# Layer 2 of a four-layer convolution block: PSUM operands on VectorE for statistics and query products, none of those products on GpSimd, value sums in two banks

**Profiler page.** How to read it: one execution, slowest core, us unless ns; L and a number is a source line. 1 busy time by engine, 2 the same in 40 slices (tenths; PEclk the granted TensorE clock), 3 DMA queues, 4 the chain that set the end, 5 groups by cost and what they waited for, 6 DMA issues and landing times.

```text
span 148.7 us, 3357 instructions; the slowest of 8 cores (146.9 to 148.7 us)
## 1 busy us (share of the span) xinstructions
PE 128.0 (86%) x1398; PEld 68.5 (46%) x1398; DVE 89.2 (60%) x204; ACT 71.5 (48%) x143; POOL 33.6 (23%) x48
## 2 busy tenths in 40 slices
PE   5996798997959598999998779999898899778791
PEld 3553576664414344444438655333435466132250
DVE  5379923267751267686846532938565943797951
ACT  3537850155281759685835275712103605954400
POOL 8528600000000000000004301600582103970300
PEclk9999999999999999999999999999999999999999
DMA  5899810000000000000000000000000000164001
GB/s 124 223 284 315 289 38 4 0 4 4 0 0 4 0 0 0 0 0 0 4 0 4 0 4 0 0 0 4 0 0 0 2 4 0 50 115 109 4 0 54
DMA packets 4510, 6.13 MB, mean 41 GB/s; under 512 B 768, under 2 KB 3344, under 8 KB 4496
## 3 DMA queue, kind: packets, MB, share of 16 engines
q1 hardware_dynamic: 4320, 5.91, 14.1%
q10 hardware_dynamic: 176, 0.02, 0.1%
HBM read 5.52 MB, written 0.40 MB: 40 GB/s over the span
## 4 chain that ended last, share of the span: by engine, by line
PE 56%; DVE 24%; ACT 7%; issue 4%; DMA 4%; SPq 2%; POOL 1%; DVEq 0%; ACTq 0%
PE psum L698 22%; DVE reached L1268 4%; PE psum L516 4%; PE psum L522 3%; DVE near_products L1202 3%; PE psum L903 3%; PE psum L763 2%; DMA weighted<-scratch 2%; PE psum L636 2%; PE psum L528 2%; DMA qk_weights<-qk 2%; PE psum L852 2%; SPq L422 1%; POOL weighted L485 1%; DVE weighted L1238 1%
## 5 line engine op out<-in xcount | busy, mean ns | idle before, releaser
L698 PE MATMUL psum<-keys_and_wv_then_pairs,w_w 128*64 128x392 f32 (+4 forms) x144 | 25.6, 506 | 2.1 <-DVE keys_and_wv_then_pairs L1128 1.5
L698 PEld LDWEIGHTS psum<-keys_and_wv_then_pairs,w_w 128*64 128x64 f32 x144 | 11.6, 135 | 15.8 <-issue 12.9
L903 PE MATMUL psum<-reached,act_tables 128*32 128x392 f16 (+2 forms) x288 | 14.4, 308 | 3.3 <-DVE reached L1268 3.2
L461 POOL COPY map_c<-keys_and_wv_then_pairs 32x392 f32<-32x392 f32 (+1 forms) x8 | 3.0, 370 | 63.0 <-DVE keys_and_wv_then_pairs L1157 62.6
L528 PE MATMUL psum<-idle_zeros 128*128 128x256 bf16 x91 | 14.5, 296 | 1.0 <-DVE table_warmer L989 1.0
L698 PE MATMUL psum<-keys_and_wv_then_pairs,w_dw 128*64 128x336 f32 (+2 forms) x48 | 8.6, 506 | 2.9 <-DVE keys_and_wv_then_pairs L1121 1.8
L528 PEld LDWEIGHTS psum<-idle_zeros 128*128 128x128 bf16 x91 | 8.3, 105 | 5.7 <-issue 3.1
L903 PEld LDWEIGHTS psum<-reached,act_tables 128*32 128x32 f16 x288 | 5.7, 95 | 9.9 <-DVE reached L1268 5.9
L1507 ACT ACTIVATE argument<-psum,vectors 128x392 f16<-128x392 f32 (+2 forms) x6 | 3.0, 532 | 14.8 <-PE psum L873 8.5
L495 POOL TENSOR_SCALAR above_first_break<-argument 128x392 f16<-128x392 f16 (+2 forms) x6 | 7.0, 1185 | 12.7 <-ACT argument L1507 12.7
L1136 DVE TENSOR_SCALAR keys_and_wv_then_pairs<-psum,vectors 64x392 f32<-64x392 f32 (+5 forms) x15 | 8.2, 547 | 2.2 <-PE psum L698 2.1
(11 more groups left out here) (195 smaller groups left out, 235.3 us busy)
## 6 DMA issues: line engine op xcount, KB each, us to landing
weighted<-scratch SPq DMA_DIRECT2D x8, 98.0 KB, 3.0
w_l<-pack_l SPq DMA_DIRECT2D x1, 576.0 KB, 10.0
w_dw<-pack_dw SPq DMA_DIRECT2D x2, 256.0 KB, 8.6
w_gate<-pack_gate SPq DMA_DIRECT2D x1, 464.0 KB, 8.2
x_windows<-xw SPq DMA_DIRECT2D x2, 196.0 KB, 3.0
x_parity<-xp SPq DMA_DIRECT2D x1, 392.0 KB, 4.8
near_products<-xq SPq DMA_DIRECT2D x1, 392.0 KB, 7.1
w_w<-pack_w SPq DMA_DIRECT2D x2, 192.0 KB, 8.6
```

The lines of the kernel that those rows point to most:

```text
L698: mm = nc.tensor.matmul(psum[MAIN[h], bk, 0:n * SIDE], w[:, x, h, :], maps[h][:, span(h, first, n, entries), x:x + SIDE], start=(x == 0 an ...
L903: mm = nc.tensor.matmul(psum[32 * j:32 * j + 32, bk, 0:n], tab[:, coef, s, :], masks[:, u % 2, s, j, 0:n], start=(s == 0), stop=(coef == 0 ...
```

**Timings so far.**

| | before |
|---|---|
| time, median of 3 (lowest to highest) | 150.77 us (150.62 to 151.09) |
| the profiled execution: its time | 150.82 us |
| its span on the slowest core (all cores) | 148.7 us (146.9 to 148.7) |
| TensorE busy | 128.0 us, 86% |
| VectorE busy | 89.2 us, 60% |
| ScalarE busy | 71.5 us, 48% |
| GpSimd busy | 33.6 us, 23% |
| granted TensorE clock of that core | 1.0 of full |
| chain that ended last | PE 56%, DVE 24%, ACT 7%, issue 4%, DMA 4% |

**Task.**

```python
def layer2(x):
    residual = x
    out = conv2d(x, conv1_w, conv1_b, PAD)              # 3x3, 32 channels
    mu = mean(out, axis=(2, 3)); var = var(out, axis=(2, 3))
    out = (out - mu) * rsqrt(var + EPS)
    x = where(out >= 0, out, 0.2 * out)
    out1 = conv2d(x, conv2_w, conv2_b, PAD)
    mask = sigmoid(conv2d(x, mask_w, mask_b, PAD))
    xm = x * mask
    q, k, v = conv1x1(xm, q_w, q_b), conv1x1(pad(xm), k_w, k_b), conv1x1(pad(xm), v_w, v_b)
    sims = [sum(q * k[shifted by i, j], axis=channel) for i in range(3) for j in range(3)]
    attn = softmax(stack(sims), axis=-1)
    out2 = sum(attn[n] * v[shifted by n] for n in range(9))
    return residual + out1 * mask + (1 - mask) * out2
```

**Change tried.** The statistics read conv1's PSUM banks on VectorE, without the bias, and ScalarE copies each chunk out afterwards; the bias is added to the mean. VectorE normalises the first chunk in place of ScalarE. The two query chunks go to one PSUM bank and are not copied out; all nine products are VectorE operations that add the bias and multiply, reading PSUM. Each value matmul is split in two, for 8 and 7 rows, into two banks, and each half of the mixed map waits for its own bank alone.

```diff
@@ -79,18 +79,17 @@
 YROWS = MROWS + 1
 MASK_CHUNKS = [(0, MROWS // 2), (MROWS // 2, MROWS // 2)]
 Q_CHUNKS = [(0, MROWS // 2), (MROWS // 2, XROWS - MROWS // 2)]
-Q_BANKS, FIRST_COPY_BANKS = [2, 6], [0, 3]
+Q_BANK, FIRST_COPY_BANKS = 2, [0, 3]
 Y_CHUNKS = [(0, MROWS // 2 + 1), (MROWS // 2 + 1, YROWS - MROWS // 2 - 1)]
 
 TAPS = 9
 NBLK = 3 * HALF
 NBLKS = XW // NBLK
 PIECES = 3
-POOL_TAPS = [3, 6]
 TAP_ORDER = [4, 3, 5, 1, 7, 0, 2, 6, 8]
 PAIRED = [3, 5, 7]
 V_ORDER = [0, 1, 3, 5, 8, 7]
-SPREAD_BANKS = [3, 4, 5, 7]
+SPREAD_BANKS, VALUE_BANKS = [3, 4, 5, 7], [6, 0]
 SPREADS_BEFORE = [[4], [5], [6, 7, 8], [], [], []]
 SLOPE = 0.2
 EPS = 1e-5
@@ -287,7 +286,6 @@
 
         shifts = [(0, 1), (1, 0), (1, 1)]
         xvar = [sb(f"shifted_{n}", [128, XROWS + a, HALF + c]) for n, (a, c) in enumerate(shifts)]
-        qmap = sb("near_query", [128, XW])
         prod = sb("near_products", [128, TAPS, XW])
 
         early = prod[:, :, :].rearrange("p t n -> p (t n)")
@@ -308,7 +306,7 @@
         plain = sb("masked_plain_and_residual", [128, XW])
 
 
-        mixed = qmap
+        mixed = sb("mixed", [128, XW])
         x5 = sb("layer3_input", [128, XW])
         x4 = sb("layer3_out", [128, CW])
         both = sb("layer3_sums", [128, CW])
@@ -388,7 +386,7 @@
             x_main x_next0 x_next1 x_edge x_banks seed_act seed_dve l1_c1 hid_act hid_dve l1_c2 x_act x_dve xr_copy
             c1_mm y0_ready bn bn_agg mom tot_mm norm_step sd z_ready y_ready
             mask_mm mask_act xm_ready unmask
-            q_mm q_ready var_mm var_ready prod_ready prod_pool near_mm near_raw near_in near_max near_sub near_exp near_sum near_rec
+            q_mm var_mm var_ready prod_ready near_mm near_raw near_in near_max near_sub near_exp near_sum near_rec
             near_split    near_lo nt_mm nt_ev c2_mm c2_act plain_a plain_ready
             bc_mm wv_ready pair_ready v_mm mixed
             h_mm xh_ready scr0 scr1 rep_in0 rep_in1 rep_mm rep_act rep_dve mask_set sign_set above a_mm t1_ready b_mm t3_ready c_mm f_ready
@@ -466,12 +464,6 @@
             pool.wait_ge(S["mask_act"], 2)
             nc.gpsimd.tensor_scalar(unmask[:, :], mask[:, 0:XW], -1.0, 1.0, ALU.mult, ALU.add
                                     ).then_inc(S["unmask"], 1)
-
-            pool.wait_ge(S["q_ready"], len(Q_CHUNKS))
-            for n in POOL_TAPS:
-                pool.wait_ge(S["var_ready"], copies_needed(TAP_ORDER[n]))
-                nc.gpsimd.tensor_tensor(rows(prod[:, n, :]), rows(qmap[:, :]), neighbour(TAP_ORDER[n]), ALU.mult
-                                        ).then_inc(S["prod_pool"], 1)
 
             pool.wait_ge(S["c2_act"], 1)
             nc.gpsimd.tensor_tensor(plain[:, :], plain[:, :], mask[:, 0:XW], ALU.mult).then_inc(S["plain_a"], 1)
@@ -767,6 +759,7 @@
                 mm.then_inc(S["c1_mm"], 1)
             idle(5, 3)
             pe.wait_ge(S["mom"], 2)
+            pe.wait_ge(S["y0_ready"], C1_BANKS.index(7) + 1)
             nc.tensor.matmul(psum[:, 7, 0:2], W["avg"], moments[:, :], start=True, stop=True).then_inc(S["tot_mm"], 1)
 
 
@@ -792,8 +785,8 @@
 
             for k, (r0, nr) in enumerate(Q_CHUNKS):
                 pe.wait_ge(S["xm_ready"], k + 1)
-                nc.tensor.matmul(psum[:, Q_BANKS[k], 0:nr * HALF], qk2[:, :], inner(PA, r0, nr), start=True, stop=True
-                                 ).then_inc(S["q_mm"], 1)
+                nc.tensor.matmul(psum[:, Q_BANK, cols(r0, nr)], qk2[:, :], inner(PA, r0, nr), start=True, stop=True,
+                                 skip_group_check=True).then_inc(S["q_mm"], 1)
                 shifted_copy(0, r0, nr, FIRST_COPY_BANKS[k])
             for n in (1, 2):
                 shifted_copy(n, 0, XROWS + shifts[n][0], 3 + n)
@@ -804,10 +797,7 @@
                                  sel_kb[:, :], inner(PA, 0, XROWS), start=True, stop=False, skip_group_check=True)
             for n, t in enumerate(TAP_ORDER):
                 u, i = divmod(t, 3)
-                if n in POOL_TAPS:
-                    pe.wait_ge(S["prod_pool"], POOL_TAPS.index(n) + 1)
-                else:
-                    pe.wait_ge(S["prod_ready"], n + 1 - sum(m < n for m in POOL_TAPS))
+                pe.wait_ge(S["prod_ready"], n + 1)
                 last = all(s % 3 != i for s in TAP_ORDER[n + 1:])
                 mm = nc.tensor.matmul(psum[32 * i:32 * i + 32, 7, 0:XW], sel[:, u, :], prod[:, n, :], start=False,
                                       stop=last, skip_group_check=True)
@@ -849,8 +839,10 @@
                     pe.wait_ge(S["pair_ready"], PAIRED.index(n) + 1)
                 else:
                     pe.wait_ge(S["wv_ready"], n + 1)
-                nc.tensor.matmul(psum[:, 6, 0:XW], W["v"], weighted[:, n, :], start=(n == V_ORDER[0]),
-                                 stop=(n == V_ORDER[-1]), skip_group_check=True).then_inc(S["v_mm"], 1)
+                for k, (r0, nr) in enumerate(D_CHUNKS):
+                    nc.tensor.matmul(psum[:, VALUE_BANKS[k], 0:nr * HALF], W["v"], weighted[:, n, cols(r0, nr)],
+                                     start=(n == V_ORDER[0]), stop=(n == V_ORDER[-1]), skip_group_check=True
+                                     ).then_inc(S["v_mm"], 1)
 
             for n in range(len(SPREAD_BANKS)):
                 spread(n)
@@ -1161,8 +1153,8 @@
 
 
             for k, (r0, nr) in enumerate(C1_CHUNKS):
-                dve.wait_ge(S["y0_ready"], k + 1)
-                nc.vector.bn_stats(stats[:, k, :], UA[:, cols(r0, nr)]).then_inc(S["bn"], 1)
+                dve.wait_ge(S["c1_mm"], k + 1)
+                nc.vector.bn_stats(stats[:, k, :], psum[:, C1_BANKS[k], 0:nr * HALF]).then_inc(S["bn"], 1)
             dve.wait_ge(S["bn"], len(C1_CHUNKS))
             nc.vector.bn_aggr(norm[:, 0:2], stats[:, :, :].rearrange("p k s -> p (k s)")).then_inc(S["bn_agg"], 1)
             dve.wait_ge(S["bn_agg"], 1)
@@ -1177,13 +1169,21 @@
                                            ).then_inc(S["norm_step"], 1)
             dve.wait_ge(S["norm_step"], 2)
             nc.vector.tensor_scalar(var, neg_var, -1.0, EPS, ALU.mult, ALU.add).then_inc(S["norm_step"], 1)
+            nc.vector.tensor_tensor(mean, mean, vcol("c1b"), ALU.add).then_inc(S["norm_step"], 1)
             dve.wait_ge(S["sd"], 1)
             nc.vector.reciprocal(rstd, sd).then_inc(S["norm_step"], 1)
-            dve.wait_ge(S["norm_step"], 4)
+            dve.wait_ge(S["norm_step"], 5)
             nc.vector.scalar_tensor_tensor(nbias, mean, -1.0, rstd, ALU.mult, ALU.mult).then_inc(S["norm_step"], 1)
+            dve.wait_ge(S["norm_step"], 6)
+            dve.wait_ge(S["y0_ready"], len(C1_CHUNKS))
+            z = UA[:, cols(*Y_CHUNKS[0])]
+            nc.vector.tensor_scalar(z, z, rstd, nbias, ALU.mult, ALU.add).then_inc(S["norm_step"], 1)
 
             for k, (r0, nr) in enumerate(Y_CHUNKS):
-                dve.wait_ge(S["z_ready"], k + 1)
+                if k == 0:
+                    dve.wait_ge(S["norm_step"], 7)
+                else:
+                    dve.wait_ge(S["z_ready"], k)
                 z = rows(UA[:, cols(r0, nr)])
                 nc.vector.scalar_tensor_tensor(inner(PB, r0, nr), z, SLOPE, z, ALU.mult, ALU.max
                                                ).then_inc(S["y_ready"], 1)
@@ -1194,13 +1194,13 @@
                                         ).then_inc(S["xm_ready"], 1)
 
 
-            dve.wait_ge(S["q_ready"], len(Q_CHUNKS))
+            dve.wait_ge(S["prep_done"], 1)
+            dve.wait_ge(S["q_mm"], len(Q_CHUNKS))
             for n, t in enumerate(TAP_ORDER):
-                if n not in POOL_TAPS:
-                    if copies_needed(t):
-                        dve.wait_ge(S["var_ready"], copies_needed(t))
-                    nc.vector.tensor_tensor(rows(prod[:, n, :]), rows(qmap[:, :]), neighbour(t), ALU.mult
-                                            ).then_inc(S["prod_ready"], 1)
+                if copies_needed(t):
+                    dve.wait_ge(S["var_ready"], copies_needed(t))
+                nc.vector.scalar_tensor_tensor(rows(prod[:, n, :]), rows(psum[:, Q_BANK, 0:XW]), V2[:, 8:9],
+                                               neighbour(t), ALU.add, ALU.mult).then_inc(S["prod_ready"], 1)
 
             scores_in = psum[0:NBLK, 0, 0:NBLKS * 96].rearrange("p (n i w) -> p n i w", i=3, w=32)[:, :, :, 0:12]
             scores_in = scores_in.rearrange("p n i (u j) -> p n j u i", u=3)
@@ -1237,11 +1237,11 @@
                 spread_out = psum[:, SPREAD_BANKS[n % len(SPREAD_BANKS)], 0:XW]
                 nc.vector.tensor_tensor(rows(weighted[:, n, :]), rows(spread_out), neighbour(t), ALU.mult).then_inc(S["wv_ready"], 1)
 
-            dve.wait_ge(S["v_mm"], len(V_ORDER))
             dve.wait_ge(S["unmask"], 1)
-            for r0, nr in D_CHUNKS:
+            for k, (r0, nr) in enumerate(D_CHUNKS):
                 c = cols(r0, nr)
-                nc.vector.scalar_tensor_tensor(mixed[:, c], psum[:, 6, c], vcol("vb"), unmask[:, c], ALU.add, ALU.mult
```

(13 more changed lines are left out.)

**Estimate beforehand.** No engine is full; layer 2 is one serial chain across TensorE, ScalarE and VectorE. 0.4 + 0.25 + 0.75 - 0.2 = 1.2 us off 150.77 gives 149.6 us, range 149.1 to 150.5.

**After the run.** New time over old: 0.9927, so faster.

The changed kernel takes 150.07 us (median of 6 runs, 149.81 to 150.26), the kernel before 151.06 us beside it (median of 6, 150.62 to 151.43). The medians differ by 0.99 us. The ratio is 0.9927 with a 95% interval of 0.9905 to 0.9948, which is 0.8 to 1.4 us less.

What follows compares the result with a forecast made beforehand.

Steps and rivals of the forecast that it cites:

- Statistics: After the last conv1 matmul, VectorE reads PSUM directly instead of waiting for ScalarE's 0.35 us copy: about 0.4 us saved.
- Normalisation: First half of the normalisation: in-place VectorE operation on 252 elements, 0.3 to 0.4 us, replaces ScalarE's; about 0.25 us saved.
- Query products: ScalarE's second query copy (0.42 us) leaves the path; nine PSUM products at 0.51 us need 4.6 us: 0.75 us saved.
- Value sums: Twelve narrow passes take about 2.4 us, with no gain; weight loads that no longer hide may cost 0.2 us.
- The slower side: Three-operand PSUM products take 0.8 us and more, nine at least 7.2; stage 1.5 us later, about 151.8 us; chance 0.05.
- The end of the chain: The chain behind the changed steps is serial, so it should keep the 1.2 us gain.

**Why the prediction was right, and where its terms missed.**

**Outcome.** Forecast were 149.6 us, 1.2 us off, within 149.1 to 150.5; measured were 150.07 us, 0.99 us off (ratio 0.9927, 0.9905 to 0.9948). Of the 0.47 us between the two times about 0.3 lies in the kernel before, which took 151.06 us beside the changed one instead of 150.77, and about 0.2 in the gain. The main cause is as forecast: layer 2 is one serial chain, and three waits for ScalarE left it. From the first conv1 matmul to the next layer's first argument the chain went from 35.85 to 34.87 us (medians of eight cores), 0.98 us: the copy of a conv1 chunk ahead of the statistics (0.37), the first half of the normalisation (0.20), the copy of the query map ahead of the products (0.39), and 0.08 at the value sums; the other stretches together lost 0.06. With the query stage alone put back the chain was 0.33 us longer and the kernel took 150.24 us. With the statistics alone put back the chain was 0.39 us longer and the kernel took 150.65 us, 0.23 us of that by a gap far behind. That the sum came within 0.2 us of the gain is in part luck: the query products brought 0.41 us less than forecast and the value sums 0.28 us more.

**Statistics, forecast 0.4 us.** Right: the last chunk's statistics now start when TensorE ends, and the stretch to the merging took 5.61 instead of 5.98 us. With the copy put back ahead of them it took 5.99 us. The extra add of the bias cost nothing, as forecast: the stretch behind, to the activation, took 2.80 us with it and 2.81 us without.

**Normalisation, forecast 0.25 us.** Right in mechanism, 0.20 us in size. VectorE's operation on 252 elements took 0.41 us, just above the forecast 0.3 to 0.4, against 0.60 us on ScalarE; VectorE's activation of the same 252 elements had taken 0.42 us in the kernel before. No run put this step alone back; the 0.20 us is the difference of traces.

**Query products, forecast 0.75 us: the mis-sized term.** The stage gave 0.34 us. (The forecast's own end times, 97.4 against 98.1 us, make 0.7.) Taking the copy out of the path was worth 0.39 us, close to the 0.42 us of the copy. The step that failed was to price the nine products at the 0.51 us of plain PSUM multiplies. These also add a bias per partition, and that operand costs 0.06 us each time: the eight behind the first took 4.59 us, and 4.11 us with the bias left out. That is 0.48 us, more than the 0.41 us the term missed; the second product's wait for the shifted copy had been in the forecast. From the first product to the copy of the sums the time did not fall, 6.31 before and 6.36 us after: the 0.70 us that came back with GpSimd's two products gone went to the bias (0.48) and to that wait (0.27: without the bias this part took 5.90 us, from SBUF operands without the wait 5.63 us).

The price of 0.8 us for the six products of the kernel before was a misreading: it is a mean, and no product had it. Four followed each other at 0.51 us; the two that ran beside GpSimd's two products took 1.50 and 1.38 us and ended 0.45 us after them. With all nine on VectorE from SBUF operands, eight took 4.13 us, and the stage 7.84 us with the copy still on the path, against 8.18 us in the changed kernel and 8.52 us before. Removing GpSimd's products is what made room; reading PSUM takes the copy off the path but is no faster by itself than reading SBUF here (4.11 against 4.13 us for eight plain products). The Trainium skill, page "VectorE: DVE Perf Modes", section "Why PSUM operands drop a tier", has fp32 work with a PSUM operand at the single rate, and the same page's section "The perf-mode tier table" puts a two-tensor fp32 operation from SBUF there too. The runs agree, with these 4.11 and 4.13 us.

**Value sums, forecast a loss of 0.2 us.** Wrong in sign. Weight loads of the twelve narrow passes stayed hidden (2.40 against 2.38 us). The forecast held that the plain products, which stand between in TensorE's program, use up the earlier half. In the kernel before they were done before the mixed half was ready, so TensorE waited for it: the six passes behind the sums took 1.20 us, with the split 1.10 us, and 1.27 us when only the split was undone (0.07 us of that because VectorE began the mixed half later there than in the kernel before).

**The slower side**, products with three operands at 0.8 us and more, did not come: they took 0.65 us each and followed each other at 0.56 us. Its price came from products that GpSimd held up.

**The end of the chain.** The forecast that the serial rest keeps the gain agrees with the times (0.99 us), while the first pair of traces showed 0.44 us at the last result. A second trace of the kernel before, read the same way, left 0.81 us: the stretch with the copies through memory took 18.58 us in one execution of the kernel before and 18.94 us in the other. The changed kernel took 19.12 us there, and 18.79 us with only the value sums put back, so the rest is within what this stretch moves.

**What to carry to other kernels.**

Price an instruction by a row with the same operands: at 128x420 a scalar per partition added to a two-tensor operation cost 0.06 us on 0.51. Look at the shortest and longest of a merged row before its mean is used as a price: 0.8 us was the mean of four products at 0.51 us and two at 1.3 to 1.4 from one start to the next. Before moving work off a helper engine, ask whether the helper slows the engine it helps: here the products and their sums took 6.31 us with two of nine products on GpSimd and 5.63 us with none. On a serial chain small steps add up and can be read from the trace to 0.05 us, long before the times tell them apart.

**What was not expected.**

Two variants of the changed kernel lost 0.22 us more far behind the edit: the one in which ScalarE copies the query map out again and VectorE makes all nine products from SBUF (the SBUF variant), and the one in which the statistics read ScalarE's copy again. From the next layer's first argument to VectorE's first multiply there all kernels take 3.46 to 3.47 us; then the chain shows time in which VectorE waited for nothing that the profile shows. The chain of the SBUF variant on core 2, and then that of the changed kernel:

```profile
115.24 0.06 DVE a_times_x L1274
115.30 0.41 issue
115.72 1.10 DVE reached L1268 x3
```

```profile
115.78 0.06 DVE a_times_x L1274
115.84 0.19 issue
116.03 1.10 DVE reached L1268 x3
```

The instructions there are the same, 0.41 against 0.19 us before the next starts. That is why the SBUF variant, 0.35 us ahead of the changed kernel at the first argument, was 0.13 us ahead at the copies of arguments and measured the same (149.93 and 150.07 us). What makes the gap is open. Both variants changed the number of instructions or waits ahead of it, but so did others that don't show it. On every core the profile has 185 VectorE instructions, waits included, up to that multiply in these two, and 180, 183 or 186 in the other kernels; the place in the program may be what matters, which no run tested.

Also, the copies of arguments through memory are the least steady part: from the first copy out to the last result the eight cores of the kernel before needed 18.0 to 18.9 us in one execution and 18.7 to 19.4 us in another, where up to that copy they agree within 0.05 us.
